# Unread TensorE products in the opening of a language-model tower kernel

**Profile.** One profiled execution on the slowest core, in us unless ns is written; L12 is line 12 of the kernel. 1 busy time (PEld: TensorE's weight loads), 2 busy tenths in 40 slices (PEclk: granted clock), 3 DMA queues, 4 the chain that ended last, 5 costly groups with the idle time before them and its releaser, 6 DMA issues. The chain is left out here.

```text
span 1023.7 us, 26003 instructions
## 1 busy us (share of the span) xinstructions
PE 985.0 (96%) x8192; PEld 822.8 (80%) x8192; DVE 757.3 (74%) x1932; ACT 706.8 (69%) x1609; POOL 760.9 (74%) x1102
## 2 busy tenths in 40 slices
PE   0799999999999999999999999999999999999998
PEld 0568888888888888888888888888888888888887
DVE  5788777777777777777778778778778678778553
ACT  3586776777777776777777776776776676776654
POOL 5678778777777777777777777777777787776554
PEclk9899999999999999999999999999999999999999
DMA  6243444353443443443443343345343343343332
GB/s 197 63 83 73 97 76 89 89 96 77 88 101 72 90 103 73 89 100 75 90 96 82 85 94 88 79 94 88 79 94 89 70 102 87 80 94 73 73 63 63
DMA packets 229031, 89.46 MB, mean 87 GB/s; under 512 B 206112, under 2 KB 224032, under 8 KB 228896
## 3 DMA queue, kind: packets, MB, share of 16 engines
q1 hardware_dynamic: 222752, 71.01, 34.2%
q0 software_dynamic: 6144, 16.79, 5.5%
HBM read 20.65 MB, written 16.78 MB: 37 GB/s over the span
## 5 line engine op out<-in xcount | busy, mean ns | idle before, releaser
L481 POOL TENSOR_TENSOR hid_l<-hid,hid_h 128x512 f16<-128x512 f32 x192 | 222.1, 1158 | 18.0 <-ACT hid_h L830 15.9
L1285 DVE SCALAR_TENSOR_TENSOR hid<-ps_u,sg 128x512 f32<-128x512 f32 x192 | 131.4, 685 | 110.7 <-POOL hid_l L481 84.3
L1711 PE MATMUL ps_g<-y_t,gate_w 128*128 128x256 f16 x1536 | 199.0, 273 | 1.0 <-ACT sg L824 1.0
L1711 PE MATMUL ps_u<-y_t,up_w 128*128 128x256 f16 x1536 | 199.0, 273 | 0.0
L1742 PE MATMUL ps_d<-down_w,hid_h 128*128 128x256 f16 x768 | 177.8, 273 | 1.5 <-POOL hid_l L481 1.5
L1742 PE MATMUL ps_d<-down_w,hid_l 128*128 128x256 f16 x768 | 177.8, 273 | 0.0
L1711 PEld LDWEIGHTS ps_g<-y_t,gate_w 128*128 128x128 f16 x1536 | 150.0, 98 | 29.9 <-issue 1.7
L1711 PEld LDWEIGHTS ps_u<-y_t,up_w 128*128 128x128 f16 x1536 | 150.2, 98 | 17.4
L400 POOL DMA_INDIRECT raw<-table,idx_all x128 | 134.5, 1051 | 31.7 <-issue 16.2
L824 ACT ACTIVATE sg<-ps_g 128x512 f32<-128x512 f32 x192 | 112.6, 587 | 24.5 <-PE ps_g L1711 24.4
L1635 PE MATMUL ps_k<-wqkv_h,x_t 128*128 128x512 f16 x256 | 98.0, 383 | 26.6 <-DVE wqkv_l L1101 25.2
(11 more groups left out here) (95 smaller groups left out, 2268.0 us busy)
## 6 DMA issues: line engine op xcount, KB each, us to landing
out<-result SPq DMA_DIRECT2D x64, 256.0 KB
raw<-table,idx_all POOLq DMA_INDIRECT x128, 3.3
x_t<-x_hl SPq DMA_TRANSPOSE x64
o_t<-o_hl SPq DMA_TRANSPOSE x64, 3.9
y_t<-y_hl SPq DMA_TRANSPOSE x64, 3.1
wqkv_f<-w_qkv SPq DMA_DIRECT2D x1, 768.0 KB, 5.4
gate_i<-w_gate SPq DMA_DIRECT2D x1, 768.0 KB, 9.3
up_i<-w_up SPq DMA_DIRECT2D x1, 768.0 KB, 11.2
```

The costliest lines, as they stand in the source:

```text
L481: pool.tensor_tensor(hid_l[:, 2 * p:2 * p + 2, :], hid[:, p, :, :], hid_h[:, 2 * p:2 * p + 2, :], ALU.subtract).then_inc(hl_done, 1)
L1285: dve.scalar_tensor_tensor(hid[:, p, :, :], ps_u[:, :, :], 0.5 / INT8, sg[:, n % 2, :, :], ALU.mult, ALU.mult).then_inc(hid_done, 1)
L1711: last = pe.matmul(dst[:, j, :], w[:, c, cols], y[:, half, c, :, :].rearrange("p t d -> p (t d)"), start=(half == 0 and j == 0 and c == 0) ...
```

**Old kernel.**

| | us |
|---|---|
| median of 3 | 1027.37 (1024.17 to 1027.92) |
| profiled execution | 1025.45 |
| its span | 1023.7 |
| TensorE busy with products | 985.0 (96%), 8192 products |
| VectorE busy | 757.3 (74%) |
| ScalarE busy | 706.8 (69%) |
| GpSimd busy | 760.9 (74%) |
| mean granted TensorE clock | 0.996 |

**Task.**

```python
def reference(x, table, W_qkv, qn_w, kn_w, W_out, b_out, w_gate, w_up, w_down):
    h = take(fake_quantize(table, 32), x)             # 128 x 128 tokens, D = 256
    h = h + attn(layernorm(h))                        # 16 heads of 16
    h = h + ffn(layernorm(h))                         # 768 hidden

def attn(x):
    q, k, v = split(x @ W_qkv, 3)
    q, k = relu(rmsnorm(q, qn_w)), relu(rmsnorm(k, kn_w))
    kv = einsum('bhnd,bhne->bhde', k, v)
    out = einsum('bhnd,bhde->bhne', q, kv)
    out = out / (einsum('bhnd,bhd->bhn', q, k.sum(n)) + 1e-6)
    return out @ W_out + b_out

def ffn(x):
    return (silu(x @ (w_gate / 127).T) * (x @ (w_up / 127).T)) @ (w_down / 127).T
```

**Modification.** TensorE's program gets a function that issues n products of 128 stationary columns with 256 moving columns (the wqkv_h tile with itself) into the bank ps_u, which nobody reads. The first call waits until wqkv_h is complete; the others have no wait. There are ten calls in the opening: 18 products at the start, and 78 in nine further places. No other engine's program is changed.

```diff
--- before.py
+++ after.py
@@ -1624,6 +1624,15 @@
 
         @block.tensor
         def _(pe):
+            def warm(bank, n):
+
+                for _ in range(n):
+                    pe.matmul(bank, wqkv_h[:, 0, 0:P], wqkv_h[:, 0, 0:D], start=True, stop=True)
+
+            def warm_up(n):
+                pe.wait_ge(wqkv_high, 2)
+                warm(ps_u[:, 0, :], n)
+
             def project_kv(g, t):
                 if g == 0 and t == 0:
                     pe.wait_ge(wqkv_low, 2)
@@ -1745,34 +1754,44 @@
                 last.then_inc(down_done, 1)
 
             def opening():
+                warm_up(18)
                 project_kv(0, 0)
                 project_q(0)
                 project_kv(0, 1)
+                warm(ps_u[:, 0, :], 6)
                 query_sums(0)
+                warm(ps_u[:, 0, :], 9)
                 kv_product(0, 0)
                 kv_product(0, 1)
+                warm(ps_u[:, 0, :], 7)
                 attend(0, 0)
                 attend(0, 1)
+                warm(ps_u[:, 0, :], 25)
                 project_kv(1, 0)
                 project_q(1)
                 project_kv(1, 1)
                 project_out(0)
                 query_sums(1)
+                warm(ps_u[:, 0, :], 5)
                 kv_product(1, 0)
                 kv_product(1, 1)
+                warm(ps_u[:, 0, :], 7)
                 attend(1, 0)
                 attend(1, 1)
                 project_kv(2, 0)
                 project_kv(2, 1)
                 project_q(2)
+                warm(ps_u[:, 0, :], 11)
                 kv_product(2, 0)
                 kv_product(2, 1)
+                warm(ps_u[:, 0, :], 4)
                 query_sums(2)
                 project_out(1)
                 project_kv(3, 0)
                 project_kv(3, 1)
                 attend(2, 0)
                 attend(2, 1)
+                warm(ps_u[:, 0, :], 4)
                 project_q(3)
                 kv_product(3, 0)
                 gate(0, 0)
```

**After the run.** Change in run time: -0.17%.

The changed kernel took 1023.83 us (median of 20 runs, 1022.58 to 1025.12), the kernel before 1025.09 us (20 runs, 1022.90 to 1028.21). The ratio is 0.9983, with a 95% interval of 0.9976 to 0.9991: 1.7 us faster, between 0.9 and 2.5. The 1027.37 us of before was a median of three runs that lay high in this range.

What follows compares the result with a forecast made beforehand. TensorE bounds the kernel once the opening is over. Gains of 0 (first projections), 1.95 (second) and up to 0.5 (attention, earlier data), less up to 0.5 for overrunning fillers, sum to 2.0 us: 1027.4 to 1025.4 us, range 1022.6 to 1028.2.

Steps and rivals of the forecast that it cites:

- Two stretches of half clock at 1.95 us each: First and second projections: each time some 3.9 us run at 1.2 GHz instead of 2.4, costing 1.95 us.
- The first stretch, the first projections at half clock, gives nothing to the end: First projections: full clock ends them near 29.3 instead of 31.3, but most is swallowed; 0 in the sum.
- the 0.7 of the forecast: Key products after the first projections: move by about 0.7 us only, as GpSimd issues gathers until 30.98.
- The 25 products reach 38.8, so the second projections start no earlier than before: Ahead of the second projections: 25 products take 2.7 us from about 36.1 to 38.8; start no earlier than 38.71.
- The 25 are what brings the full clock: Second projections: behind the 25 products they start at full clock, which gives 1.95 us.
- The later fillers fit in their gaps at a small loss: Further fillers, 4 to 11 products each (0.4 to 1.2 us): fit gaps of about their size, overrunning up to 0.5.

**Why the prediction was right, and where its steps were not.**

The forecast was 1025.4 us from 1027.4, 2.0 us less; measured were 1023.83 us against 1025.09, a ratio of 0.9983 or 1.7 us less (0.9 to 2.5).

**The main cause of the outcome is that the second projections run at full clock.** In the profiled executions they took 5.97 us before (38.71 to 44.68), the first 4.2 us of it at a granted clock of 0.5, and 3.91 us after (38.92 to 42.83). The 2.06 us less, and a start 0.21 us later, are the 1.86 us by which the first FFN block came earlier, and behind it TensorE has no slack. With the 18 products of the start alone, which leave these projections at half clock, the kernel took 1.0003 times the time of before; with everything but those 18 it took 0.9985.

The granted clocks of all executions bear this out. In 20 of 48 executions of the kernel before the clock did not fall (mean 1.000), and they took 1023.02 to 1024.64 us, medians 1023.59 and 1023.66: as much as the changed kernel with 1023.83, whose clock held in 20 of 20. In the other 28 the mean was 0.994 to 0.997 and the medians 1026.32 and 1027.32. Here the forecast was lucky. It took the fall of the clock for certain, and added up 2.0 us from one profiled execution. The change gives nothing where the clock holds anyway and 2.5 to 3.5 us where it falls, and the median of 1.7 us is a mixture of the two that comes out near the forecast. The 1027.4 us that it started from is the middle one of three executions, two of which took as long as those with the fall.

- *Two stretches of half clock at 1.95 us each.* Right for the second (2.06). The Trainium skill, "TensorE: Matmul & The Clock Gate", section "What's actually happening", describes a gate with two levels that goes by how busy TensorE has been recently; by that, the trace agrees: the granted clock was at 0.50 or 1.00, and with the gaps ahead of the wait filled it stayed at 1.00 over 1.93 us of idle time. Two things that the step took for constant are not. The clock fell in 28 of 48 executions and not in all. And the 3.9 us at half clock were 4.2 us of the second projections in the trace of before, but 2.0 us (37.68 to 39.7) with the start alone, where the clock fell and rose earlier.
- *The first stretch, the first projections at half clock, gives nothing to the end.* Right for this change, but only because the 25 products stand behind it. The key products came 1.09 us earlier (33.51 to 32.42), 0.34 of it because the weights were there earlier; the other 0.75 is the 0.7 of the forecast, which GpSimd's gathers let through. A new wait of 0.69 us, for VectorE to leave the PSUM of the query projections, lies in front of it. These 0.75 us reach x_t in every kernel with the 18 products (issued 9.6 us after the first product, against 10.4 to 11.0 in the three without), and with the 25 left out they reach the second projections, which then start at 37.96 us and not at 38.71.
- *The 25 products reach 38.8, so the second projections start no earlier than before.* The number came out (38.92), the reason did not. This is the step that failed. The attention ended at 35.7 and not 36.1, the products ended at 38.4, and TensorE then waited 0.49 us for x_t, whose transposes took 4.41 us instead of 3.11 because an instruction fetch fell into them. With 13 products of double width in their place, as long but half as many instructions, the fetch came at 42 to 43 us, there was no wait, and the kernel took 0.9970 of the time of before.
- *The 25 are what brings the full clock.* So the sum had it, without saying it: it booked the 1.95 us behind them. Without them the kernel was faster still, 1022.11 us against 1025.25, a ratio of 0.9970 (0.9959 to 0.9981), and the first FFN block came 36.66 us after the first product instead of 37.76. The 22 products in the small gaps ahead of the attention hold the clock: in the trace with these 22 alone it stayed at 1.00 through the wait, though one of that kernel's 12 executions shows a mean of 0.997 and five show 0.998. By the starts of the second projections, 14.02 us after the first product with the 25, 13.43 with the 13 wide ones and 12.72 without either, about 0.7 us of the brake is the products' length and 0.6 us the fetch; each is from one execution. The kernels with the 13 wide products and with neither both took 0.9970 of the time of before, so the times do not tell the two parts of the brake apart.
- *The later fillers fit in their gaps at a small loss.* Right, with a loss of nothing: 19.84 us against 19.83 from the end of the second projections to the first FFN block, and the same point (62.66) with all 31 left out.

What stays open is why the clock of the kernel before falls in some executions and not in others, and how far. The executions of before with a fall mostly have a mean granted clock of 0.995, and the profiled one has 0.996. Where in the span the others run at half clock is not on record, since each kernel has one profile; the two profiles account for 1.9 of the 2.5 to 3.5 us between an execution with the fall and the changed kernel.

**What to carry to other kernels.**

Where TensorE waits for data just ahead of a block on the critical path and its granted clock falls there, look at the gaps before that wait. Here filling the small gaps (22 products of 0.11 us) kept the clock over 1.9 us of idle time, while filling the wait itself added a queue in front of the data. Filler costs instructions as well as time: wide operations give the same busy time for fewer instructions, and moving the instruction stream shifts its fetches against every later transfer. To judge a change of this size, add up starts and durations between two fixed points of the trace; the medians here resolve about 1 us. And sort the executions by their granted clock before comparing medians: here one kernel had two kinds of execution, 2.7 to 3.7 us apart, and its one profile showed only one of them.

**What the hardware showed that was not expected.**

- **An instruction fetch can stop DMA transposes.** In four of four cases in which a packet of queue 8 fell into a set of x_t transposes that TensorE was waiting for, they were late: 4.41 and 4.35 us from issue to use near 35 us, 4.69 and 4.74 near 107 us. Near 35 us it was 3.11 or 3.12 in the four kernels that waited for x_t with no fetch in it, and near 107 us the six others used it after 3.99 to 4.01 us without waiting. Over all 192 DMA transposes of each of the eight traces, those with a packet of queue 8 among their own, or up to 0.3 us ahead, took over 2.2 us from their first to their last packet in 30 of 51 cases, and the others in 27 of 1485; the usual time is 1.4 us. Near 35 us the flow fell from 200 to 10 GB/s or less for about 1.3 us. The Trainium skill, "Runtime: NRT & Kernel Launch", section "Instruction fetch mechanics", says that an engine's instructions are refilled in 16 KiB blocks over a DMA queue, and calls the cost mostly hidden. The trace agrees on the size, 68 packets for 1.11 MB; the cost was not hidden here, 0.4 to 0.6 us of TensorE waiting each time. Why the transposes stop is not shown.
- **The delay from the first product to full clock is no constant.** Behind the same start, 18 products after an idle opening, the clock rose about 2.8 us (3.49 us for the 18 against 4.02 all at half clock, so about 13 of them at 0.213 us), 5.3 us and 6.0 us after the first one, with the whole change, with the start alone and without the 25. With the real projections as the first products it was 4.0 us before, 5.3 without the 18, and 5.1 with the 22 alone. So, as an estimate, each start that finds the clock down costs half of 2.8 to 6.0 us, 1.4 to 3 us of TensorE's time, and one execution does not tell which.
- **The granted clock of a stretch is not enough at the start.** All stretches from 20 to 30 us show 1.00, while the first products of 256 columns come every 0.21 us, half as fast as the 0.11 us of later ones, which is the level of 1.2 GHz; the distances tell it. The mean granted clock of an execution leaves out this first stretch in the same way.
